# A hybrid layer on one core: feed-forward pieces placed ahead of the attention scores' second half, and the rank step spread through the search

## The chip, the cores and the metric

The kernel runs on one core of one Trainium2 chip. The metric is the device time in microseconds (us). The engines that matter are TensorE (PE, its weight loads PEld), VectorE (DVE), ScalarE (ACT) and GpSimd (POOL); SyncE (SP) issues the few DMAs. Each engine works through its own instruction stream in order, and the streams meet at semaphores.

## The reference, cut to what matters

Four sublayers follow one another on `x` of shape (2, 512, 256): a state-space mixer, a feed-forward, an attention, and the same feed-forward again, each behind a layer norm and with a residual sum. The change touches the attention and the feed-forward pieces that run inside it.

```python
# attention: 16 heads of 16, 4 prefix keys, top 64 of the scores of each query
scores = einsum('bhqd,bhkd->bhqk', q, k) / HEAD_DIM ** 0.5
scores = where(causal, NEG_INF, scores)
topk_vals, topk_idx = top_k(scores, 64)
masked = full(NEG_INF).at[topk_idx].set(topk_vals)
out = einsum('bhqk,bhkd->bhqd', softmax(masked), v)
# feed-forward: dense gelu(x W1 + b1 + low-rank part of expert e), mixed over the top 2 of 8 experts, then W2
```

So every query row needs its 64th largest score as a threshold. The kernel finds it without sorting.

## The kernel before

Batch and head work is cut into 32 groups, 16 for each of the two batches. A group is one tile of 128 queries with 4 heads. In the first 8 groups of a batch the query tile alternates between t=1 and t=2, in the last 8 between t=3 and t=0, and a group works on `(t+1)*128+4` keys. So the even groups of the second half are the widest (516 keys), the odd ones the narrowest (132).

A loop over steps k issues, on every engine, pieces of several groups in a fixed hand-written order (`LAG` is 4):

- TensorE: `scores(k+1)` in two pairs of heads, (0, 1) and (2, 3), which share two PSUM banks, so the second pair waits until VectorE has taken the first; `across_tail(k-4)`, which waits for VectorE's `mask_tails(k-4)`; `across(k-4)` in two pairs (scores turned round, with the mask added), where the second pair waits for ScalarE's exponents of the first; `burst(k)`; `tensor_slot` (below); `values(k-4)`, which wait for the exponents.
- `burst(k)` is a short run of matmuls into one PSUM bank: tails of scores for wide groups, the column sum `BAD` of flags of group k-3 (waits for the last rank op, L1842, or, for groups whose first rows have at most 64 keys (t=0), for GpSimd's `spare_few`, L1699), and a transpose of the heads of group k-5. `exchange(b, k)` on VectorE, first thing in its step k+1, waits for the burst, copies the flags and normalises.
- VectorE in step k: `exchange` of step k-1; `choose(k-4)`, a branch on the flags which seldom runs `general`, a slow exact search; `mask(k-4)` for four heads; `mask_tails(k-4)`; `take_scores(k+1)` for heads 0 and 1; `largest_below(k-2)` (the 16 largest candidates below a guessed threshold, in two pairs of heads, four passes each); `take_scores` for heads 2 and 3; a `vector_slot`. `find_rank(k-3)`, four small dependent ops (stages 0 to 3: L1828, L1834, L1840, L1842), picks the threshold from the candidates and ScalarE's count. In the kernel before it is interleaved with the four masks, one stage ahead of each.
- ScalarE in step k: `take_heads(k-5)` (after the values), counts `c1(k-1)` and `c0(k)`, `exponents(k-4)`, count `c2(k-2)`, and last a `scalar_slot`.
- GpSimd: small threshold steps between the counts, `negate`, `spare_few`, and its own slot.

The feed-forward run of the other batch is cut into numbered slots and rides in the same loop: `slot(b, k)` gives slot number `n = k - (16 b - 1) + 4`. Slots 4 to 11 each hold the hidden layer's piece f = n-4: `pe_slot(f-1, 1)`, `pe_base(f)`, `pe_slot(f, 0)` on TensorE; slot 12 is the last `pe_slot`; 13 to 16 are the `pe_ranks`, 18 to 21 the four `pe_down`. On ScalarE the slot of the same number runs the GELUs `act_gelu(f-1, 1)` and `act_gelu(f, 0)`, which wait for TensorE's pieces. `pe_slot(f-1, 1)` in turn waits for `act_gelu(f-1, 0)`, one slot before, and `pe_ranks` for the last GELU.

Before and after the full steps of a batch stand ramp steps (only scores and counts) and drain steps (no scores).

Of the kernel before, what the change touches and what calls it, by code (L numbers as in the profile page):

```python
# [974 lines left out]
def tensor_slot(F, pe, r, n):  # L975

    half = FT // 2
    if n == 0:
        F.pe_turn(pe, r)
    elif n == 1:  # L980
        F.pe_logits(pe, r)
    elif n == 2:
        F.pe_index(pe, r)
    elif n == 3:
        F.pe_weights(pe, r)
    elif n < FRONT + FT:
        f = n - FRONT
        if f:
            F.pe_slot(pe, r, f - 1, 1)
        F.pe_base(pe, r, f)  # L990
        F.pe_slot(pe, r, f, 0)
    elif n == FRONT + FT:
        F.pe_slot(pe, r, FT - 1, 1)
    elif n < 17:
        s, part = divmod(n - 13, 2)
        F.pe_ranks(pe, r, s, range(part * half, (part + 1) * half))
    elif 18 <= n < 22:
        F.pe_down(pe, r, n - 18)
# [47 lines left out]
def attention(nc, T, F, out):  # L1046
# [8 lines left out]
    with ExitStack() as ctx:  # L1055
# [128 lines left out]
        def place_of(g):  # L1184

            sizes, j = divmod(g % GPB, GPB // 2)
            odd, half = divmod(j // 2, KT)
            return g // GPB, ((1, 2), (3, 0))[sizes][j % 2], odd, half
# [23 lines left out]
        def scored(g):  # L1212
            return min(width(g), SEQ)
# [15 lines left out]
        def mine(b, g):  # L1229
            return b * GPB <= g < (b + 1) * GPB  # L1230
# [7 lines left out]
        def slot(b, k):  # L1238
            n = k - (b * GPB - 1) + FRONT
            return b + 1, n  # L1240

        @block.tensor
        def _(pe):
# [72 lines left out]
            def scores(g, us):  # L1316
                b, t, odd, half = place_of(g)
                mq, lo, top = odd * KT + half, t * P, scored(g)
                if g or us[0]:
                    pe.wait_ge(s_y, g * GH + us[0])  # L1320
                for u in us:
                    own = slice(u * SLOT, (u + 1) * SLOT)
                    pe.matmul(banks(g, u), qT[own, mq, t * P:(t + 1) * P], kT[own, half, 0:top], start=True,  # L1323
                              stop=False, skip_group_check=True)
                for u in us:
                    pe.matmul(banks(g, u)[:, lo:top], T.ident_b[:, :], T.mask_b[:, 0:top - lo], start=False,  # L1326
                              stop=True, skip_group_check=True).then_inc(s_sc, 1)
# [113 lines left out]
            for b in range(BATCH):  # L1441
                project(b)
                moments(b)
                for k in steps(b):
                    ahead, late = mine(b, k + 1), mine(b, k - LAG)
                    if ahead:
                        scores(k + 1, (0, 1))
                    if late:
                        across_tail(k - LAG)
                        across(k - LAG, (0, 1))  # L1450
                    if ahead:
                        scores(k + 1, (2, 3))
                    if late:
                        across(k - LAG, (2, 3))
                    if has_burst(b, k):
                        burst(b, k)
                    tensor_slot(F, pe, *slot(b, k))
                    if late:
                        values(k - LAG, (0, 1))
                        values(k - LAG, (2, 3))  # L1460
                for n in range(b * TPB, (b + 1) * TPB):
                    turn_tokens(n)
                for n in range(b * TPB, (b + 1) * TPB):
                    finish(n)
                pe.wait_ge(s_x, (b + 1) * TPB)
# [261 lines left out]
        def _(dve):  # L1727
# [92 lines left out]
            def find_rank(g, stage):  # L1820


                t, q = place_of(g)[1], g % 2
                shape = [P, GH, DEPTH - 1]
                if stage == 0:
                    dve.wait_ge(s_m16, (g + 1) * GH)
                    dve.wait_ge(s_c2, (g + 1) * GH)
                    ins = dve.tensor_tensor(place[:, :, :], rank[:, t, :].unsqueeze(1).to_broadcast(shape),  # L1828
                                            c2[:, q, :].unsqueeze(2).to_broadcast(shape), ALU.is_equal)
                    signal(ins)  # L1830
                dve.wait_ge(s_dve, done[0])
                if stage == 1:
                    for n in range(2):
                        ins = dve.tensor_tensor(picked[:, n, :, :], place[:, :, :], m16[:, q, :, n:n + DEPTH - 1],  # L1834
                                                ALU.mult)
                    signal(ins)
                elif stage == 2:
                    if g >= 2:
                        dve.wait_ge(s_mb, (g - 1) * GH)
                    signal(dve.tensor_reduce(thr[:, q, :, :], picked[:, :, :, :], AX_X, ALU.add))  # L1840
                elif stage == 3:
                    dve.scalar_tensor_tensor(bad[:, q, 0:GH], thr[:, q, 1, :], 0.0, thr[:, q, 0, :], ALU.max, ALU.is_ge,  # L1842
                                             accum_out=bad[:, q, GH:GH + 1]).then_inc(s_rank, 1)
# [101 lines left out]
            for b in range(BATCH):  # L1945
                dve.wait_ge(F.s_x, (b + 1) * TPB)
                norm.vector(dve, b)
                if b:
                    F.dve_norm(dve, 2)
                    F.dve_normed(dve, 2)  # L1950
                dve.wait_ge(s_one, 5)
                for t in range(TPB if b == 0 else 0):
                    link(dve.tensor_scalar(rank[:, t, :], T.iota16[:, 0:DEPTH - 1], 2.0,
                                           float((t + 1) * P + PRE - 2 * (TOPK - 1)), ALU.mult, ALU.add))
                for t in range(TPB):
                    dve.wait_ge(s_v, b * TPB + t + 1)
                    for half in range(KT):
                        cols = slice(half * P, (half + 1) * P)
                        ins = dve.tensor_tensor(
                            v[:, t, half, :, :, 0:AD].rearrange("p odd slot d -> p slot odd d"),  # L1960
                            ps[:, VB[t % 2], cols].rearrange("p (slot odd d) -> p slot odd d", slot=HPT, odd=2),
                            T.rows[:, R_BV + half * P:R_BV + (half + 1) * P].rearrange(
                                "p (slot odd d) -> p slot odd d", slot=HPT, odd=2), ALU.add)
                    ins.then_inc(s_vs, 1)
                if b:
                    vector_slot(F, dve, 2, 1)
                moments(b)
                for k in steps(b):
                    if k - 1 in steps(b) and has_burst(b, k - 1):
                        exchange(b, k - 1)  # L1970
                    if mine(b, k - LAG):
                        choose(k - LAG)
                    for u in range(GH):
                        if mine(b, k - 3):
                            find_rank(k - 3, u)
                        if mine(b, k - LAG):
                            mask(k - LAG, u)
                    if mine(b, k - LAG):
                        mask_tails(k - LAG)
                    if mine(b, k + 1) and apart(k + 1):  # L1980
                        place_tails(k + 1)
                    if mine(b, k + 1):
                        take_scores(k + 1, 0)
                        take_scores(k + 1, 1)
                    if mine(b, k - 2):
                        for us in ((0, 1), (2, 3)):
                            for stage in range(4):
                                largest_below(k - 2, us, stage)
                    if mine(b, k + 1):
                        take_scores(k + 1, 2)  # L1990
                        take_scores(k + 1, 3)
                    if mine(b, k + 1) and apart(k + 1):
                        join_tails(k + 1)
                    r, n = slot(b, k)
                    vector_slot(F, dve, r, n - 1)
                dve.wait_ge(s_sc, (b + 1) * GPB * GH)
                for t in range(TPB):
                    ins = dve.tensor_tensor(xa[:, t, :], T.x[:, b * TPB + t, :], T.rows[:, R_BO:R_BO + DM], ALU.add)
                link(ins)
                for n in range(b * TPB, (b + 1) * TPB):  # L2000
                    residual(n)
                dve.wait_ge(s_x, (b + 1) * TPB)
# [137 lines left out]
```

## Time and profile before

| | us |
|---|---|
| median of 3 runs (lowest to highest) | 1079.51 (1078.28 to 1082.76) |
| the profiled execution | 1077.45 |
| its span, first to last instruction | 1075.7 |
| first attention loop, roughly | 329 to 640 |
| second attention loop, roughly | 705 to 990 |

In a row of a timeline stand start (from the span's start), duration, engine, line, operation, what it writes and reads, shape and count; in brackets the idle time of the engine before it and who released it. A wait that has no releaser in the profile is marked "issue".

### The profile page before, as it was taken

How to read it: one execution, taken by the hardware profiler on the slowest of the kernel's cores; microseconds unless marked ns; L12 is line 12 of the kernel's file. 1: busy time of each engine (PE TensorE's matmuls, PEld its weight loads, DVE VectorE, ACT ScalarE, POOL GpSimd, SP SyncE). 2: the span in 40 equal slices, each digit the busy share in tenths (PEclk: the TensorE clock that was granted, in tenths of full speed). 3: DMA queues.
4: the chain of work that ended last, by engine and by line, in shares of the span. 5: the costliest groups of instructions: out<-in, count | busy, mean ns of one | idle time of the engine just before them, and what ended most of it. 6: DMA issues, size and time to landing. Idle time of an engine off the chain costs nothing. (4 is left out here: it accounts for less than half of the span.)

```text
span 1075.7 us, 14152 instructions
## 1 busy us (share of the span) xinstructions
PE 816.2 (76%) x4292; PEld 495.2 (46%) x4292; DVE 640.5 (60%) x2079; ACT 443.2 (41%) x1210; POOL 273.1 (25%) x752
## 2 busy tenths in 40 slices
PE   1857778599797677578668777876587987977899
PEld 0335435445663243244336654732344544655546
DVE  1636446343313887888888723328878888873333
ACT  0422333032133858446345432248378546543140
POOL 2124023221001633223322400026144333240030
PEclk9969789699898878667668888778668868888899
DMA  8000000000000000000000000000000000000000
GB/s 300 0 1 1 1 1 0 1 0 1 1 3 1 1 2 2 1 1 2 1 2 2 1 2 0 2 1 1 2 1 2 2 2 1 7 12 7 1 0 20
DMA packets 7114, 10.38 MB, mean 10 GB/s; under 512 B 1216, under 2 KB 5952, under 8 KB 7008
## 3 DMA queue, kind: packets, MB, share of 16 engines
q1 hardware_dynamic: 7008, 9.23, 2.5%
q8 instruction: 34, 0.56, 0.2%
q14 instruction: 72, 0.59, 0.2%
HBM read 8.13 MB, written 1.05 MB: 9 GB/s over the span
## 5 line engine op out<-in xcount | busy, mean ns | idle before, releaser
L1543 ACT ACTIVATE a_junk<-a_y,a_thr 128x516 bf16<-128x516 f32 (+3 forms) x384 | 211.0, 552 | 1.1 <-POOL a_thr L1653 1.1
L1771 DVE TENSOR_SCALAR_CACHE_REDUCE a_y<-ps,a_shift 128x260 f32<-128x260 f32 (+3 forms) x128 | 65.4, 548 | 59.9 <-PE ps L1326 50.2
L1557 ACT ACTIVATE a_prT<-ps 128x256 f32<-128x256 f32 (+3 forms) x128 | 53.0, 431 | 115.6 <-PE ps L1387 114.9
L1377 PE MATMUL ps<-a_qT,a_kT 32*128 32x128 f32 x640 | 70.6, 362 | 33.1 <-ACT a_prT L1557 33.1
L1323 PE MATMUL ps<-a_kT,a_qT 32*128 32x260 f32 (+3 forms) x256 | 66.6, 564 | 28.2 <-DVE a_y L1771 26.6
L1360 PE MATMUL ps<-a_qT,a_k_end 128*16 128x128 f32 x64 | 15.0, 324 | 89.6 <-DVE a_mt L1895 86.8
L844 POOL TENSOR_TENSOR f_aT<-f_aT,f_wT 128x512 f32<-128x512 f32 x32 | 42.3, 1330 | 149.0 <-ACT f_aT L831 149.0
L1377 PEld LDWEIGHTS ps<-a_qT,a_kT 32*128 32x128 f32 x640 | 54.9, 244 | 45.8 <-ACT a_prT L1557 39.5
L770 PE MATMUL ps<-f_tm,b1l 128*128 128x512 f32 x128 | 72.5, 680 | 0.0
L1543 ACT ACTIVATION_READ_ACCUMULATOR a_junk<-a_y,a_thr 128x1 f32 x384 | 72.2, 188 | 0.0
L761 PE MATMUL ps<-xnT,w 128*128 128x512 f32 x128 | 69.0, 671 | 0.6 <-ACT f_aT L831 0.6
L778 PE MATMUL ps<-f_aT,w2a 128*128 128x512 f32 x128 | 65.1, 663 | 1.6 <-ACT f_aT L831 1.6
L1809 DVE SCALAR_TENSOR_TENSOR a_below<-a_y,a_thr 128x260 f32<-128x260 f32 (+3 forms) x128 | 64.8, 547 | 0.0
L793 PE MATMUL ps<-w2a,f_aT 128*128 128x256 f32 x256 | 64.5, 410 | 0.0
L1659 POOL TENSOR_SCALAR a_w<-a_c 128x4 f32<-128x4 f32 x32 | 9.9, 310 | 205.3 <-ACT a_junk L1543 205.3
L1816 DVE MATCH_REPLACE8 a_below<-a_m,a_below 128x260 f32<-128x260 f32 (+3 forms) x128 | 60.4, 479 | 0.0
L831 ACT ACTIVATE f_aT<-ps,cols 128x512 f32<-128x512 f32 x64 | 42.5, 687 | 38.9 <-PE ps L770 38.6
L793 PEld LDWEIGHTS ps<-w2a,f_aT 128*128 128x128 f32 x256 | 53.5, 213 | 8.8 <-issue 1.0
L1814 DVE MAX8 a_m<-a_below 128x8 f32<-128x260 f32 (+3 forms) x128 | 56.8, 485 | 0.0
L1818 DVE MAX8 a_m<-a_below 128x8 f32<-128x260 f32 (+3 forms) x128 | 56.6, 483 | 0.0
L1888 DVE TENSOR_SCALAR a_mb<-a_y,a_thr 128x260 bf16<-128x260 f32 (+3 forms) x128 | 49.5, 391 | 4.5 <-issue 3.5
L1385 PE MATMUL ps<-ident_b,a_nh 128*128 128x256 bf16 (+3 forms) x128 | 50.5, 399 | 0.0
(275 smaller groups left out, 1644.2 us busy)
## 6 DMA issues: line engine op xcount, KB each, us to landing
w2a<-in_w2a SPq DMA_DIRECT2D x1, 1536.0 KB, 13.8
w_in<-in_w_in SPq DMA_DIRECT2D x1, 1288.0 KB, 8.8
x<-in_x SPq DMA_DIRECT2D x1, 1024.0 KB, 5.2
w<-in_w SPq DMA_DIRECT2D x1, 1024.0 KB, 11.4
out<-x SPq DMA_DIRECT2D x8, 128.0 KB, 1.7
w_out<-in_w_out SPq DMA_DIRECT2D x1, 512.0 KB, 9.8
b1l<-in_b1l SPq DMA_DIRECT2D x1, 512.0 KB, 12.1
wq<-in_wq SPq DMA_DIRECT2D x1, 512.0 KB, 9.1
```

The lines of the kernel that those rows point to most:

```text
L761: pe.matmul(self.hidden_bank(r, f), T.w1[:, k, f * P:(f + 1) * P], xT[:, k, :], start=(k == 0), stop=False, skip_group_check=True)
L770: pe.matmul(self.hidden_bank(r, f), T.b1l[:, f * P:(f + 1) * P], self.tm[:, s, :], start=False, stop=True, skip_group_check=True).then_inc ...
L778: last = pe.matmul(T.ps[:, bank, :], T.w2a[:, f, DM:DM + P], self.aT[:, s, f, :], start=(f == 0), stop=(f == FT - 1))
L793: pe.matmul(out, self.aT[:, 0, f, cols], T.w2a[:, f, 0:DM], start=(f == 0), stop=False)
L1323: pe.matmul(banks(g, u), qT[own, mq, t * P:(t + 1) * P], kT[own, half, 0:top], start=True, stop=False, skip_group_check=True)
L1377: pe.matmul(ps[:, TB[u % 2], j * P:(j + 1) * P], kT[own, half, j * P:(j + 1) * P], qT[own, mq, t * P:(t + 1) * P], start=(j == 0), stop=Fa ...
L1543: act.activation(junk[:, u % 2, 0:width(g)], y[:, g % YR, u, 0:width(g)], ACT.Sign, bias=bias(u), scale=-1.0, accum_out=out[:, g % 2, u:u ...
L1771: dve.tensor_scalar(y[:, g % YR, u, 0:scored(g)], banks(g, u), shift[:, t, h:h + 1], None, ALU.add, ALU.max, accum_out=ymax[:, g % YR, u:u ...
L1809: dve.scalar_tensor_tensor(z, yu, thr2[:, q, u:u + 1], yu, ALU.is_lt, ALU.mult).then_inc(s_low, 1)
L1814: dve.max(m16[:, q, u, 0:8], z).then_inc(s_low, 1)
L1816: dve.match_replace(z, m16[:, q, u, 0:8], z, SENT).then_inc(s_low, 1)
L1818: dve.max(m16[:, q, u, 8:16], z).then_inc(s_m16, 1)
```

## The change

Two orders are changed; no operation is added or removed. On TensorE, `tensor_slot` moves from behind the burst to behind the first pair of scores. On VectorE, the four stages of `find_rank(k-3)` move from between the masks: stage 0 behind the first half of the search, stage 1 behind the second half, stage 2 behind it, ahead of `take_scores(k+1, 2)`, and stage 3 between the last two `take_scores`.

```diff
                     if ahead:
                         scores(k + 1, (0, 1))
+                    tensor_slot(F, pe, *slot(b, k))
                     if late:
                         across_tail(k - LAG)
                         across(k - LAG, (0, 1))
...
                     if has_burst(b, k):
                         burst(b, k)
-                    tensor_slot(F, pe, *slot(b, k))
                     if late:
                         values(k - LAG, (0, 1))
...
                     for u in range(GH):
-                        if mine(b, k - 3):
-                            find_rank(k - 3, u)
                         if mine(b, k - LAG):
                             mask(k - LAG, u)
...
                         for us in ((0, 1), (2, 3)):
                             for stage in range(4):
                                 largest_below(k - 2, us, stage)
+                            if mine(b, k - 3):
+                                find_rank(k - 3, us[0] // 2)
+                    else:
+                        for stage in range(2 if mine(b, k - 3) else 0):
+                            find_rank(k - 3, stage)
+                    if mine(b, k - 3):
+                        find_rank(k - 3, 2)
                     if mine(b, k + 1):
                         take_scores(k + 1, 2)
+                    if mine(b, k - 3):
+                        find_rank(k - 3, 3)
+                    if mine(b, k + 1):
                         take_scores(k + 1, 3)
```

## Rows read from the trace of the kernel before

**Rows 1.** Attention loops: length; busy PE, PEld, DVE, ACT, POOL; granted clock; DMA share, GB/s.
```profile
329.00:640.00 311.00, 225.70 (x1433) 131.33 (x1435) 234.19 (x794) 162.60 (x505) 96.40 (x322) 0.75 0.01 1
...
705.00:990.00 285.00, 221.88 (x1418) 129.04 (x1418) 212.53 (x738) 161.43 (x503) 97.68 (x320) 0.78 0.01 3
```
**Rows 2.** Waits of VectorE, second loop: total us, times, longest.
```profile
DVE a_y L1771 <- PE ps L1326: 26.9, 12, 5.1
DVE a_flags L1867 <- PE ps L1349: 16.3, 6, 9.2
DVE a_place L1828 <- ACT a_junk L1543: 14.1, 11, 1.6
```
**Rows 3.** Waits of TensorE, second loop.
```profile
PE ps L1360 <- DVE a_mt L1895: 30.7, 8, 13.5
```
**Rows 4.** What L1771 waits for, 430 to 580 us: total us, times.
```profile
  PE ps L1326: 4.0, 3
```
**Rows 5.** What L1771 waits for, 805 to 926 us.
```profile
  PE ps L1326: 8.2, 5
```
**Rows 6.** Timeline of VectorE, steps 22 and 23.
```profile
788.89 0.14 DVE L1867 COPY a_flags<-ps 1x5 f32<-1x5 f32 x1
...
790.91 0.22 DVE L1828 TENSOR_TENSOR a_place<-a_rank,a_c 128x60 f32<-128x60 f32 x1 [1.53 <-ACT a_junk L1543]
...
792.88 0.17 DVE L1895 TENSOR_TENSOR a_mt<-a_mb,a_nh 128x16 bf16<-128x16 bf16 x1
795.33 0.62 DVE L1771 TENSOR_SCALAR_CACHE_REDUCE a_y<-ps,a_shift 128x388 f32<-128x388 f32 x1 [2.27 <-PE ps L1326]
...
804.65 0.15 DVE L1867 COPY a_flags<-ps 1x5 f32<-1x5 f32 x1 [0.62 <-PE ps L1349]
```
**Rows 7.** Timeline of TensorE, the same stretch.
```profile
788.20 1.92 PE L770 MATMUL ps<-f_tm,b1l 128*128 128x512 f32 x2
...
792.83 1.10 PE L1396 MATMUL ps<-a_prT,a_v 128*32 128x128 f32 x24
...
795.15 0.39 PE L1360 MATMUL ps<-a_qT,a_k_end 128*16 128x128 f32 x2
...
795.59 0.71 PE L1377 MATMUL ps<-a_qT,a_kT 32*128 32x128 f32 x8
...
797.85 0.29 PE L1326 MATMUL ps<-mask_b,ident_b 128*128 128x132 bf16 x2
801.21 1.23 PE L1377 MATMUL ps<-a_qT,a_kT 32*128 32x128 f32 x8 [3.06 <-ACT a_prT L1557]
...
804.01 0.20 PE L1346 MATMUL ps<-a_bad,ones 128*1 128x5 f32 x2
```
**Rows 8.** Timeline of ScalarE, the same stretch.
```profile
787.91 0.49 ACT L1557 ACTIVATE a_prT<-ps 128x384 f32<-128x384 f32 x1 [0.47 <-PE ps L1387]
...
790.83 1.28 ACT L831 ACT_TABLE_LOAD   x1
792.12 1.51 ACT L831 ACTIVATE f_aT<-ps,cols 128x512 f32<-128x512 f32 x2
```
**Rows 9.** Timeline of TensorE, first ramp step of the second batch.
```profile
705.98 1.24 PE L1323 MATMUL ps<-a_kT,a_qT 32*128 32x260 f32 x4 [3.79 <-DVE a_y L1771]
```
**Rows 10.** Timeline of TensorE, step 29.
```profile
910.62 0.61 PE L1360 MATMUL ps<-a_qT,a_k_end 128*16 128x128 f32 x2 [3.97 <-DVE a_mt L1895]
...
917.05 5.14 PE L793 MATMUL ps<-w2a,f_aT 128*128 128x256 f32 x16
```
**Rows 11.** Timeline of VectorE, step 29.
```profile
915.85 0.73 DVE L1771 TENSOR_SCALAR_CACHE_REDUCE a_y<-ps,a_shift 128x512 f32<-128x512 f32 x1
```
**Rows 12.** Windows of steps 21 and 22, columns as in rows 1.
```profile
772.20:788.90 16.70, 15.05 (x90) 8.03 (x89) 13.78 (x43) 12.77 (x36) 6.94 (x20) 0.70 0.00 1
788.90:804.60 15.70, 12.63 (x89) 7.57 (x88) 11.22 (x44) 12.43 (x36) 5.97 (x20) 0.83 0.01 2
```
**Rows 13.** Timeline of GpSimd, a step with a group of few keys.
```profile
975.66 0.51 POOL L1696 TENSOR_SCALAR a_thr<-a_thr,tab 128x4 f32<-128x4 f32 x1 [3.29 <-DVE a_bad L1842]
```

## The prediction, written before the changed kernel ran

> **What bounds it now.** I read the busy time by stage first. In the two attention loops (329 to 640 and 705 to 990 us) TensorE is busy 225.7 of 311 and 221.9 of 285 us, VectorE 234.2 and 212.5; ScalarE has room [rows 1]. Neither of the two big engines is full, so the loops are set by waits between them, and by whichever is later in a step. The waits of VectorE come next: in the second loop it waits 26.9 us for scores (L1771 behind L1326), 16.3 us for the flags (L1867 behind the last matmul of the burst), and 14.1 us in 11 pieces before L1828 [rows 2]. These last are 1.28 us each; next to the same gap without a releaser (about 1.2 us after the branch in `choose`) almost nothing of it is ScalarE. TensorE waits 30.7 us for the mask tails (L1360 behind L1895), 13.5 of them in one step, where VectorE runs its fallback `general` [rows 3]. Of the score waits, 4.0 us (3 waits) and 8.2 us (5 waits) stand in the later, full steps of the loops [rows 4, 5].
>
> The timelines of step 22 show one round. VectorE ends the flags exchange, branches, and masks from 790.91; `mask_tails` starts at 792.88 and then VectorE idles 2.27 us, because TensorE ran its feed-forward piece (788.20 to about 792.8) and the values before the next scores [rows 6, 7]. On ScalarE the exponents end at 788.40, four counts follow, then a table load (790.83) and two GELUs, done at 793.63 [rows 8]. At the next exchange VectorE waits 0.62 us for the burst [rows 6].
>
> **The change, part by part.** A step k issues the scores of group k+1, masks and values of k-4, search of k-2, rank of k-3.
>
> *The piece goes ahead of `across_tail`.* It leaves the stretch between burst and scores. So the first score pair no longer waits behind it: of the 12.2 us of score waits in full steps [rows 4, 5] I leave a quarter, two of eight, for second score pairs, which the piece now delays: **-9.2**. In the four ramp steps of a batch the piece runs while VectorE takes the first pair: TensorE's wait of 3.79 us at 705.98 is filled [rows 9], but each later pair is uncovered by some 0.4 us, three times, so about 2.5 a batch: **-5.0** (0 to -6).
>
> It now stands before the second score pair and before the exponents' input. Where the VectorE step is short this shows. In step 29 the piece is a down projection of 5.14 us; there TensorE now waits 3.97 us for the mask tails, and VectorE takes the second pair at 915.85 with no wait [rows 10, 11]. But those 3.97 us exist only because TensorE ran ahead; after the change it can't, since the burst waits for the rank (below). I take 2 us in each of steps 13 and 29: **+4** (1 to 7). Step 24 has a lesser case (ranks behind the last GELU): **+1** (0 to 2).
>
> *The GELU comes too late for the piece.* The piece of step k begins with `pe_slot(f-1, 1)`, which waits for the GELU of f-1, and ScalarE issues that GELU last in step k-1, after the exponents and four counts. Before, a whole round lay between. After, TensorE needs it as soon as the values and first scores are out. From rows: the burst gives way at 788.20, the GELUs are done at 793.63, 5.4 us later; values and first scores take 792.83 to 795.15, 2.3 us: TensorE stands some 3 us [rows 7, 8]. Behind it are queued across, the second scores and the burst, and VectorE waits for both. The round then is a serial loop: 5.4, the piece 4.6 (788.20 to 792.83), mask tails, first half of across and second scores 3.0 (795.15 to 798.14, upper clock) to 5.0 (lower: L1377 took 0.71 against 1.23), second half of across 2.8 (801.21 to 804.01), burst 0.4 [rows 7]: 16.2 to 18.2, and some 1.5 more where the masked group is three key tiles wide instead of two. Middle, over both widths: 17.95. Steps 21 and 22 took 16.7 and 15.7 before [rows 12]; so 1.75 is lost a step, in the steps where GELU pieces meet a full step without a fallback: 5, 6, 21, 22. **+7** (0 if the wait is covered, 13 if the loop runs at the lower clock).
>
> *The rank moves.* No work goes; its ops no longer stand between the masks, so mask tails come some 0.8 us earlier and the burst's input about a whole search later. The pairing with masks hid their latencies; L1828 at 790.91 to `mask_tails` is 2.0 us for nine ops [rows 6]. Spread, two of the four still follow one another: I put 0.1 us a step on 24 steps, **+2.4** (0 to 4.5). The burst must now wait for the rank; behind it on TensorE stand the values and the next first scores, and ScalarE's copy of the heads and VectorE's exchange wait for these. Between rank and exchange on VectorE there are a score (0.62) and sometimes a feed-forward op, against some 0.6 of flags matmul and transpose (804.01 to the flags at 804.65): covered, mostly [rows 6, 7]. For groups with few keys GpSimd's `spare_few` stands between: 0.51 us and a second op after the rank [rows 13], with handovers some 0.9. Uncovered in steps 14, 16, 30, 32: **+3.6** (1 to 5.6). The steady flags waits such as the 0.62 us go: **-1** (0 to -1.6).
>
> The rank's own wait for ScalarE's last count falls inside the search: nothing. No DMA moves.
>
> *Drain.* With no scores to issue, the piece no longer precedes the values; values, heads and the next across come earlier in two steps of each batch, worth 1 us each against VectorE's waits for flags, the bulk of the 16.3 [rows 2, 6]: **-4** (0 to -6).
>
> Sum: -9.2 - 5.0 + 4 + 1 + 7 + 2.4 + 3.6 - 1 - 4 = -1.2. The profiled execution took 1077.45 us (span 1075.7), so 1076.3; the median of the runs, 1079.51, lies 2.1 above that execution, so **1078** on the median's scale.
>
> A row on the clock: across's L1377 took 0.71 us after unbroken work and 1.23 after a wait of 3.06 us; the granted clock averages 0.75 and 0.78 in the loops [rows 1, 7]. I hold it there, because the stall only moves from mask tails to GELU and rank. The Trainium skill, "TensorE: Matmul & The Clock Gate", Part 1, says that the lower level is the default and activity releases the throttle; the trace agrees with 0.71 against 1.23. By that rule, filling waits with matmuls would itself make the other matmuls faster, which is the third rival.
>
> **Rivals.** (1) *The GELU is in time, and TensorE always keeps ahead.* For it: ScalarE is busy 161.4 of 285 us [rows 1]. Against it: its order is fixed in program. Then +7 goes, most of steps 13, 24 and 29 (4), and waits for scores in steps 5, 6 and 22 (2.27 in one [rows 6]; 3 in all): 14 less, **1064**. (2) *Slower: the GELU loop decides more.* Place: from burst to `pe_slot`, in steps 5 to 8 and 21 to 24. The loop's longer end, 18.2 and 19.7, lies 2.75 above 16.2: in each of eight steps that makes 22 instead of the 8 of GELU and step 24 together, 14 more: **1092**; with the loop only half as far, 1085. It decides once TensorE stands over some 4 us a step at the piece. For it: no slack on ScalarE between the exponents and GELU [rows 8]. Against it: a step with a fallback hides it. (3) *The clock rises.* If the first half of across falls from 2.4 to 1.4 us and the piece from 4.6 to 3.8 in the six steps where TensorE is late (four with GELUs, two with down projections), 1.8 each, 11 less: **1067**. (4) *The move does nothing*, as the piece stands in front of waits as before: within 1 us of 1079.5, part of the forecast's class.
>
> **Chances.** Within 0.5% (5.4 us of the median, about what a measurement of this kernel can tell from no change): the forecast and rival 4, 0.42. Faster: rivals 1 and 3, 0.26 and 0.09. Slower: rival 2, 0.23. The forecast's own range is 1074 to 1085. The 8-in-10 range has to take in the middle of both sides: **1063 to 1089**, with about 0.1 left out at each end.
>
> **What would show it.** Score waits at L1771 in full steps fall to about 3 us in all, or that part is wrong. TensorE's waits for mask tails stay only where a fallback ran. In their place TensorE waits at L770 for the GELU (L831), some 2.5 to 3 us in steps 5, 6, 21 and 22; if there is none, rival 1 holds. L1346 waits for L1842 in long steps, and for L1699 in steps 14, 16, 30, 32. Steps 13 and 29 are longer by about 2. If the granted clock of the loops rises above 0.82, rival 3 works. The instruction gaps of 1.2 us that no releaser explains may shift by a few, which no part here counts.

## The result, and the profile after

| | us |
|---|---|
| before, median of 19 runs | 1078.23 (1074.25 to 1087.14) |
| after, median of 19 runs | 1067.13 (1062.83 to 1086.37) |
| ratio, 95% interval | 0.9902 (0.9873 to 0.9930) |
| profiled execution of after, and its span | 1063.5, 1061.7 |

The change made the kernel 1.0% faster. The time lies inside the range (1063 to 1089), but below the forecast of 1078 and outside its own range (1074 to 1085); the forecast's class, within 0.5%, was the wrong one. Of the 19 runs of after, ten took 1063 to 1067 us, four some 1073, three some 1076 and two, at the lowest granted clock (0.806), 1086; the ratio leaves these two out.

The windows of the two loops and of steps 21 and 22 after, columns as in [rows 1]; they answer to [rows 1, 12].

```profile
329.00:632.00 303.00, 219.26 (x1413) 127.55 (x1411) 235.66 (x792) 161.78 (x502) 96.87 (x321) 0.76 0.01 1
701.00:976.00 275.00, 214.62 (x1413) 124.48 (x1412) 213.02 (x738) 161.76 (x503) 98.40 (x321) 0.80 0.01 4
764.70:779.80 15.10, 13.89 (x79) 7.23 (x77) 12.99 (x42) 11.15 (x30) 6.31 (x20) 0.72 0.01 2
779.80:793.70 13.90, 11.04 (x94) 6.35 (x98) 12.50 (x44) 12.60 (x36) 6.42 (x18) 1.00 0.00 1
```

VectorE's work is the same; TensorE's own is shorter (225.7 to 219.3 and 221.9 to 214.6 us) at a granted clock of 0.76 and 0.80 instead of 0.75 and 0.78. Steps 21 and 22, which the prediction lengthened by 1.75 each, got 1.6 and 1.8 us shorter. In step 22 TensorE held the upper level throughout (1.00).

The waits of VectorE and, below them, of TensorE in the second loop after (us, times, longest), for [rows 2, 3]:

```profile
DVE a_y L1771 <- PE ps L1326: 20.3, 12, 4.8
DVE a_mb L1888 <- issue: 18.4, 16, 1.2
DVE a_flags L1867 <- PE ps L1349: 14.3, 6, 8.1
```
```profile
PE ps L1346 <- POOL a_bad L1699: 14.5, 3, 5.3
PE ps L1360 <- DVE a_mt L1895: 14.0, 4, 7.3
PE ps L1346 <- DVE a_bad L1842: 13.1, 5, 5.3
PE ps L1323 <- DVE a_y L1771: 8.1, 5, 3.7
PE ps L770 <- ACT f_aT L831: 6.5, 3, 2.8
PE ps L1377 <- ACT a_prT L1557: 2.5, 5, 0.7
```

TensorE's wait for the mask tails has halved. A new one has come that is larger than all others: 27.6 us in the burst, L1346, which waits for the late rank. The gap after the branch in `choose` has moved from L1828 to the first mask, L1888, as "issue".

The same answer by steps. A step k runs from one flags copy (L1867) to the next in VectorE's timeline, in the profiled executions:

| stretch | before | after | difference | predicted |
|---|---|---|---|---|
| the two ramps | 95.63 | 87.47 | -8.2 | -5.0 |
| steps 5, 6, 21, 22 | 64.52 | 57.11 | -7.4 | +7 |
| other full steps | 261.56 | 254.54 | -7.0 | -9.2 |
| steps 13, 29 | 21.40 | 26.45 | +5.0 | +4 |
| step 24 | 13.97 | 15.32 | +1.4 | +1 |
| steps 14, 16, 30, 32 | 65.99 | 66.47 | +0.5 | +3.6 |
| steps 15, 17, 18, 31, 33, 34 | 68.79 | 67.23 | -1.6 | -4 |
| between the loops | 66.83 | 70.51 | +3.7 | 0 |

With -0.4 ahead of the loops this is the span's -14.0. (The +2.4 and -1 of the prediction were spread over all steps, and some of the -9.2 belongs to steps 5, 6 and 22.)

### The profile page after: what moved, and what is told of

It reads as the page before. It is cut to its first block and busy times, and to the rows that moved or that the text cites. A ratio compares the mean times of both kernels' runs of the same rounds, so it can differ in the third digit from the quotient of the medians.

```text
span 1061.7 us, 14182 instructions
## 1 busy us (share of the span) xinstructions
PE 810.7 (76%) x4292; PEld 491.6 (46%) x4292; DVE 642.6 (61%) x2079; ACT 443.9 (42%) x1210; POOL 274.5 (26%) x752
## 5 line engine op out<-in xcount | busy, mean ns | idle before, releaser
L1771 DVE TENSOR_SCALAR_CACHE_REDUCE a_y<-ps,a_shift 128x260 f32<-128x260 f32 (+3 forms) x128 | 67.5, 550 | 45.3 <-PE ps L1326 35.1
L1323 PE MATMUL ps<-a_kT,a_qT 32*128 32x260 f32 (+3 forms) x256 | 69.8, 571 | 17.4 <-DVE a_y L1771 15.6
L770 PE MATMUL ps<-f_tm,b1l 128*128 128x512 f32 x128 | 72.5, 680 | 12.1 <-ACT f_aT L831 12.1
L778 PE MATMUL ps<-f_aT,w2a 128*128 128x512 f32 x128 | 70.4, 709 | 2.8 <-ACT f_aT L831 2.6
L1377 PE MATMUL ps<-a_qT,a_kT 32*128 32x128 f32 x640 | 62.6, 330 | 5.1 <-ACT a_prT L1557 5.0
L761 PE MATMUL ps<-xnT,w 128*128 128x512 f32 x128 | 65.9, 645 | 0.5 <-ACT f_aT L831 0.5
L1888 DVE TENSOR_SCALAR a_mb<-a_y,a_thr 128x260 bf16<-128x260 f32 (+3 forms) x128 | 42.1, 392 | 39.4 <-issue 39.4
L793 PE MATMUL ps<-w2a,f_aT 128*128 128x256 f32 x256 | 64.4, 409 | 0.0
L1814 DVE MAX8 a_m<-a_below 128x8 f32<-128x260 f32 (+3 forms) x128 | 56.8, 485 | 0.0
L1377 PEld LDWEIGHTS ps<-a_qT,a_kT 32*128 32x128 f32 x640 | 48.8, 219 | 16.5 <-ACT a_prT L1557 9.9
L1360 PE MATMUL ps<-a_qT,a_k_end 128*16 128x128 f32 x64 | 14.2, 310 | 53.5 <-DVE a_mt L1895 52.6
L1346 PE MATMUL ps<-a_bad,ones 128*1 128x5 f32 x64 | 6.2, 168 | 56.8 <-DVE a_bad L1842 32.1
L778 PEld LDWEIGHTS ps<-f_aT,w2a 128*128 128x128 f32 x128 | 28.6, 232 | 38.3 <-issue 33.4
## 6 DMA issues: line engine op xcount, KB each, us to landing
b1l<-in_b1l SPq DMA_DIRECT2D x1, 512.0 KB, 12.2
```

What stands on the lines that cost most here:

```text
L761: pe.matmul(self.hidden_bank(r, f), T.w1[:, k, f * P:(f + 1) * P], xT[:, k, :], start=(k == 0), stop=False, skip_group_check=True)
L770: pe.matmul(self.hidden_bank(r, f), T.b1l[:, f * P:(f + 1) * P], self.tm[:, s, :], start=False, stop=True, skip_group_check=True).then_inc ...
L778: last = pe.matmul(T.ps[:, bank, :], T.w2a[:, f, DM:DM + P], self.aT[:, s, f, :], start=(f == 0), stop=(f == FT - 1))
L793: pe.matmul(out, self.aT[:, 0, f, cols], T.w2a[:, f, 0:DM], start=(f == 0), stop=False)
L1377: pe.matmul(ps[:, TB[u % 2], j * P:(j + 1) * P], kT[own, half, j * P:(j + 1) * P], qT[own, mq, t * P:(t + 1) * P], start=(j == 0), stop=Fa ...
L1771: dve.tensor_scalar(y[:, g % YR, u, 0:scored(g)], banks(g, u), shift[:, t, h:h + 1], None, ALU.add, ALU.max, accum_out=ymax[:, g % YR, u:u ...
```

## Experiments

Twelve kernels ran, every ratio against the kernel before on the same chip. Five of them make, with the kernel before and the full change (piece ahead, rank late), a table of the two moves, the piece in rows and the rank in columns:

| | rank between the masks | early | middle | late |
|---|---|---|---|---|
| piece behind the burst | 1 | 0.9965 | | 1.0369 |
| piece ahead | 0.9733 | 0.9672 | 0.9734 | 0.9902 |

**The piece alone (e1).** The full change without its late rank; against the full change, cut:

```diff
-                            if mine(b, k - 3):
-                                find_rank(k - 3, us[0] // 2)
...
                     for u in range(GH):
+                        if mine(b, k - 3):
+                            find_rank(k - 3, u)
                         if mine(b, k - LAG):
                             mask(k - LAG, u)
```

> Only the feed-forward piece is moved ahead of the mask tails; the rank step stays between the masks. Theory A (the gain is the piece's: first scores no longer stand behind it, ramp steps shorten, TensorE is busy where it waited): nearly the whole gain remains, ratio to the kernel before 0.987 to 0.992, ramps of 44 us again, steps 5, 6, 21 and 22 about 1.5 to 2 us shorter than before; by the prediction's own terms for the rank (+2.4 and +3.6) it is even up to 6 us faster than the full change, in steps 14, 16, 30 and 32 above all. Rival B (the two moves need each other: the mask tails must come earlier, so that TensorE does not stand behind the piece): under half of the gain remains, ratio 0.995 or more, and TensorE's waits for mask tails (L1360) stay near the 87 us of before instead of the 53 us of the full change.

Measured: 1051.24 us, ratio 0.9733 (0.9693 to 0.9773), a larger gain than either theory gave it. Undoing half of the change makes it 16 us faster. TensorE's waits over the whole execution (us, times, longest):

```profile
PE ps L1360 <- DVE a_mt L1895: 69.0, 11, 21.3
...
PE ps L1346 <- POOL a_bad L1699: 0.5, 2, 0.3
```

In the full change L1346 waits 56.8 us in all, here 0.5. Steps 13 and 29 take 11.05 and 10.48 us, as before (10.93 and 10.48), though the rank piece and the down projection stand ahead of the second score pair here too. Steps 5, 6, 21 and 22 got 3.3 us shorter together, not the 6 to 8 of theory A.

**The rank alone (e2).**

```diff
                         scores(k + 1, (0, 1))
-                    tensor_slot(F, pe, *slot(b, k))
...
                         burst(b, k)
+                    tensor_slot(F, pe, *slot(b, k))
```

> Only the rank step is spread through the search; the feed-forward piece stays behind the burst. Theory A: no gain or a small loss, ratio 0.999 to 1.005 (the prediction's +2.4 and +3.6, less 1 for the steady flags waits and some for mask tails that come 0.8 us earlier), ramps as before (48 us), first-score waits of VectorE as before (about 50 us in all). Rival B: the rank's place carries half of the gain or more, ratio 0.995 or less, by mask tails that come 0.8 us earlier in 24 steps.

Measured: 1119.1 us, ratio 1.0369 (1.0329 to 1.0409): a loss that neither theory had. Steps 25 and 26 in the timelines, TensorE above, VectorE below:

```profile
880.96 6.00 PE L778 MATMUL ps<-f_aT,w2a 128*128 128x512 f32 x8
886.89 1.10 PE L1396 MATMUL ps<-a_prT,a_v 128*32 128x128 f32 x24
...
900.94 0.19 PE L1346 MATMUL ps<-a_bad,ones 128*1 128x5 f32 x2 [4.23 <-DVE a_bad L1842]
901.06 0.48 PE L1349 MATMUL ps<-ident,a_ohT 128*128 128x128 f32 x1
901.33 5.19 PE L778 MATMUL ps<-f_aT,w2a 128*128 128x512 f32 x6
```
```profile
888.96 0.35 DVE L1771 TENSOR_SCALAR_CACHE_REDUCE a_y<-ps,a_shift 128x132 f32<-128x132 f32 x1 [4.72 <-PE ps L1326]
...
900.72 0.16 DVE L1842 SCALAR_TENSOR_TENSOR a_bad<-a_thr 128x4 f32<-128x4 f32 x1
```

TensorE stands 4.23 us at the burst until the rank (L1842) ends. Only then come the piece (6.00 us in the step before), the values and the first scores, and VectorE waits 4.72 us for these. So the two engines take turns: the rank is late for TensorE, and the scores are then late for VectorE. Its score waits come to 81.3 us in all, against 50.2 before.

**The rank early (e5), and in the middle (e8), with the piece ahead.** The early one, cut; the calls of the late rank go:

```diff
                     if mine(b, k + 1):
-                        take_scores(k + 1, 0)
-                        take_scores(k + 1, 1)
...
+                    for u in range(3):
+                        if mine(b, k - 3):
+                            find_rank(k - 3, u)
+                        if u < 2 and mine(b, k + 1):
+                            take_scores(k + 1, u)
...
                                 largest_below(k - 2, us, stage)
+                                if us[0] + stage == 0 and mine(b, k - 3):
+                                    find_rank(k - 3, 3)
```

> The full change, but the rank's four ops are spread over the first two takes of scores and the first pass of the search (one op, a take, one op, a take, one op, a pass, one op): the mask tails still come ahead of the rank, but the rank ends a whole search earlier. Theory R (what the full change loses against the piece alone, 1067 against 1051, is TensorE's wait in the burst for the late rank, 57 us at L1346): these waits all but vanish, and the time is that of the piece alone or better, 1044 to 1053, ratio 0.968 to 0.977; steps 21 and 22 keep the 15.2 and 13.8 us of the full change, since the mask tails are early. Rival I (the loss is the pairing: rank ops between the masks cost nothing, elsewhere they cost their latency): 1058 to 1066, with no waits at L1346.

The middle one puts a stage ahead of each pass of the search's second half:

```diff
                             for stage in range(4):
+                                if us[0] == 2 and mine(b, k - 3):
+                                    find_rank(k - 3, stage)
                                 largest_below(k - 2, us, stage)
```

> The full change with a half dose: the rank's four ops stand ahead of the four passes of the search's second half, so the rank ends a quarter of the search and one take of scores before where the full change ends it. Theory R (the cost grows with the lateness of the rank's last op): TensorE's waits at L1346 fall from 57 us to 20 to 35, and the time lies between the early rank and the full change, 1052 to 1062, ratio 0.976 to 0.985. Rival I (place does not matter as long as the ops are spread): 1047 to 1051 like the early rank; or 1067 like the full change, if the cost were only that the rank stands outside the masks.

Measured: early 1043.86 us, 0.9672 (0.9628 to 0.9716); middle 1051.02 us, 0.9734 (0.9687 to 0.9781). For the early rank theory R holds, but for steps 21 and 22, which took 14.46 and 15.34 us and not 15.2 and 13.8. TensorE's waits at L1346, in the middle kernel (a profiled execution of 1058.45 us):

```profile
PE ps L1346 <- DVE a_bad L1842: 21.9, 9, 5.1
...
PE ps L1346 <- POOL a_bad L1699: 17.6, 6, 4.0
```

That is 39.5 us, with 56.8 for the late rank and none listed for the early one; the times are 1051, 1067 and 1044. So the order is the one of theory R, but the sizes are not in step: 39.5 us of waits go with 7 us over the early rank, 17.3 more with 16 more. The middle waits are above the band expected (20 to 35), the time below it (1052 to 1062), at the edge of rival I's, and its interval overlaps that of the early rank. What is shown is that the late rank costs against both others; how the cost grows with lateness is not.

**The early rank alone (e9).** The edit of the early rank, with the piece back behind the burst.

> The fourth corner: the early rank of the earlier run, with the feed-forward piece left behind the burst. Theory R (only a rank that ends after TensorE reaches the burst costs; spread early it costs nothing): like the kernel before or up to 6 us faster, since the mask tails come 0.8 us earlier, ratio 0.994 to 1.001, no waits at L1346 for L1842. Rival I (the spread itself costs, apart from its lateness): slower, ratio 1.005 or more. Either way the piece's move is then worth 28 to 36 us with this rank, as it was 27 with the rank between the masks.

Measured: 1077.05 us, 0.9965 (0.9941 to 0.9988), with no wait at L1346 for L1842. Theory R holds: the early rank is as spread as the late one and costs nothing. In shares of the time before, the piece's move is worth 2.7% with the rank between the masks, 2.9% with it early, 4.7% with it late; the late rank costs 3.7 to 4.0% behind the old order of TensorE and 1.7 to 2.3% behind the new one.

**The piece ahead in the ramps only (e10).**

```diff
                         scores(k + 1, (0, 1))
+                    if slot(b, k)[1] < 8:
+                        tensor_slot(F, pe, *slot(b, k))
...
-                    tensor_slot(F, pe, *slot(b, k))
+                    if slot(b, k)[1] >= 8:
+                        tensor_slot(F, pe, *slot(b, k))
```

> The kernel before, with the piece ahead only in the four ramp steps of each batch and behind the burst everywhere else; the rank as before. The prediction's ramp term says -5.0 (0 to -6); the trace of the full change shows 48.1 to 43.7 and 48.5 to 44.4 us, which would make -8.5, ratio 0.992. If the ramps' gain were given back in the first full step, within 2 us of before, ratio 0.998 or more.

Measured: 1068.37 us, 0.9900 (0.9880 to 0.9920). By the timelines the ramps give 10.3 us and full steps and drains give none of it back. TensorE's granted clock in the second ramp is 0.87 (before 0.82).

**GELU ahead of the count (e3), in the full change and (e6) with the early rank.**

```diff
+                    scalar_slot(F, act, *slot(b, k))
                     if mine(b, k - 2):
                         act.wait_ge(s_thr2, k - 1)
                         count(k - 2, lambda u: thr2[:, k % 2, u:u + 1], c2, s_c2, s_rank)
-                    scalar_slot(F, act, *slot(b, k))
```

> The full change, and ScalarE issues its feed-forward GELUs ahead of the count c2(k-2) instead of behind it. The waits of TensorE's piece for the GELU in steps 5, 6, 21 and 22 (1.1 to 2.8 us each, some 13 us in all with step 20 and 24) should fall by about 0.5 us each or more. Theory A (the wait for the GELU lies on the path, as the prediction's term of the GELU loop says): 3 to 6 us faster than the full change, ratio to the kernel before 0.985 to 0.988. Rival B (the loop is not set by the GELU: TensorE has slack there): within 2 us of the full change, the steps keep their 13 to 15 us; if the later count holds up the rank, 1 to 3 us slower.

> The kernel with the early rank of the run beside it, and ScalarE's GELUs issued ahead of the count c2(k-2). Theory A (TensorE's wait for the GELU, 2 to 3 us at L770 in steps 6, 7, 22 and 23, lies on the path once the rank no longer covers it): these waits fall by 2 us each and the time by 2 to 5 us against the run beside it. Rival B (the wait for the GELU is slack): within 1.5 us of it; or slower, if the rank then waits for the later count (L1828 behind L1543).

Measured: 1064.56 us, 0.9851 (0.9813 to 0.9889) in the full change, whose interval overlaps it; with the early rank 1034.66 us, 0.9597 (0.9548 to 0.9646), 9.2 us below the early rank alone, timed beside it on the same chip. In the full change the waits at L770 fall from 12.1 to 0.9 us, and those at L1346 rise from 56.8 to 64.4: the late rank takes most of what the GELU gives. Once the rank is early, the GELU is on the path, by the medians for more than the 2 to 5 us expected (the two intervals just touch): steps 6, 22 and 24 fall from 16.46, 15.34 and 15.85 to 12.60, 13.19 and 12.32. This kernel, 4.0% below the one before and 3.0% below the full change, is the best of all.

**Two slots back behind the burst (e4).**

```diff
-                    tensor_slot(F, pe, *slot(b, k))
+                    down = slot(b, k)[1] in (13, 18)
+                    if not down:
+                        tensor_slot(F, pe, *slot(b, k))
...
+                    if down:
+                        tensor_slot(F, pe, *slot(b, k))
```

> The full change, but the pieces of slots 13 and 18 (first rank piece and first down projection, in steps 8, 13, 24 and 29) stay behind the burst. The full change lost 3.7 us in step 29, 1.4 in step 13 and 1.4 in step 24. Theory A (the piece ahead of the second score pair is what lengthens these steps): they fall back to 10.5, 10.9 and 14.0 us, and 4 to 6.5 us are won on the full change, ratio to the kernel before 0.984 to 0.987. Rival B (the loss is the later burst, since the rank now comes late): steps 13 and 29 stay at 12 us or more and at most 2 us are won; the next step may lose what this one wins.

Measured: 1074.11 us, 0.9940 (0.9902 to 0.9979). Rival B: steps 13 and 29 stay at 12.23 and 12.20 us, and steps 14 and 30 go from 16.94 and 17.07 to 19.88 and 21.23. With the late rank alone (e2) steps 13 and 29 take 12.20 and 11.58 us, in the full change 12.30 and 14.15. So the late rank lengthens these steps; the piece's place, which adds nothing by itself (e1), adds some 2 us to it in step 29.

**Waits filled with idle matmuls: in the kernel before (e7), and with the early rank (e11).**

```diff
                         scores(k + 1, (2, 3))
+                    if k in (5, 6, 15, 22, 23, 31):
+                        pe.wait_ge(s_ob, bursts(b, k) - 1)
+                        for n in range(20):
+                            pe.matmul(ps[:, OB, 3 * P:4 * P], T.ident_b[:, :], T.ident_b[:, :], start=True, stop=True,
+                                      skip_group_check=True)
```

> The kernel before, with twenty 128x128 bf16 matmuls more whose result nobody reads, in steps 5, 6, 15, 22, 23 and 31, between the second score pair and the second half of across, where TensorE waited 2.3 to 3.4 us for the exponents; the computation is that of the kernel before. It asks what a filled wait is worth by itself. Clock theory (idle TensorE loses its upper clock, and that is a good part of what the piece gives back): the second half of across (L1377) falls from 1.2 to 0.7 us for eight, the masks behind it likewise, and each of the six steps gets 0.7 to 1.4 us shorter: ratio 0.992 to 0.996. Theory A (the waits that the move removes are the gain, not the clock): within 1.5 us of the kernel before, ratio 0.999 to 1.002.

In the other kernel thirty-two such matmuls stand ahead of `tensor_slot` in steps 5, 6, 22 and 24.

> The piece ahead and the early rank, and ahead of the piece in steps 5, 6, 22 and 24 thirty-two 128x128 bf16 matmuls whose result nobody reads, some 2 us in the wait for the GELU. Clock theory (after a wait of 2.8 us the piece of step 6 ran at the lower level, 6.4 us instead of the 4.0 that it took after a wait of 2.1 in the full change): the piece takes 3.8 to 4.2 us, steps 6 and 22 fall by 1.5 to 2.4 us each, and the time by 3 to 6. Wait theory (the lateness of the GELU is the cost, whatever the clock): steps 6, 22 and 24 stay within 0.5 us, as does the sum within 2.

Measured: 1080.81 us, 1.0011 (0.9986 to 1.0036) in the kernel before, so nothing by itself. The level did follow the fill: in five of the six steps the second half of across ran at the upper level, in step 6 behind a fill of 1.28 us and a wait of 1.95 instead of a wait of 3.06,

```profile
418.48 0.71 PE L1377 MATMUL ps<-a_qT,a_kT 32*128 32x128 f32 x8 [1.95 <-ACT a_prT L1562]
```

where it took 1.23 before. The six steps got 4.4 us shorter together (step 6 0.7, step 5 hardly), but the profiled execution took 7.4 us longer between the loops, where nothing is changed, and the median does not fall. So the clock theory has its steps and not its time. With the early rank 1037.88 us, 0.9628 (0.9606 to 0.9650), timed apart from the unfilled 0.9672; steps 6, 22 and 24 fell by 3.2, 1.7 and 2.5 us. Step 6 of TensorE, unfilled and filled:

```profile
402.71 2.08 PE L770 MATMUL ps<-f_tm,b1l 128*128 128x512 f32 x2 [2.84 <-ACT f_aT L831]
404.58 3.62 PE L761 MATMUL ps<-xnT,w 128*128 128x512 f32 x4
```
```profile
398.51 3.39 PE L1451 MATMUL ps<-ident_b 128*128 128x128 bf16 x32
401.75 1.08 PE L770 MATMUL ps<-f_tm,b1l 128*128 128x512 f32 x2
402.66 1.88 PE L761 MATMUL ps<-xnT,w 128*128 128x512 f32 x4
```

Unfilled, the piece behind the GELU wait runs at the lower level (3.62 us for four matmuls), filled at the upper (1.88). The whole piece takes 3.65, 3.70 and 3.70 us in steps 6, 22 and 24, instead of 6.43, 5.40 and 6.75. In step 22 it begins as late in the step as before (4.96 us against 5.04), so the 1.7 us that this step gains are the clock's; in steps 6 and 24 it also begins 1.25 and 1.0 us sooner, since the GELU too came sooner. So the clock theory holds in these steps, and the GELU wait costs there mostly by the clock: of the 9.5 us that they gain with the GELU first (e6), the fill gives 7.3 with the GELU where it was. For the sum this is not shown, since the two kernels ran apart and their intervals overlap.

**The early rank in the drain alone (e12).** The full change, with the edit of the early rank under `if not mine(b, k + 1)`.

> The full change, with the early rank in the drain steps alone (steps without new scores); the full steps keep the late rank. In all four kernels with the late rank so far the stretch from the last flags of the first loop to the first scores of the second took 70.4 to 70.7 us, against 66.7 to 66.8 in the undisturbed ones without it. Theory R (the late rank also holds the drain): this stretch falls to 66.8, steps 15 to 18 and 31 to 34 get 1 to 4 us shorter in all, and the time is 1058 to 1062, ratio 0.981 to 0.986. Rival (the drain is late because the full steps end late in another state, not because of its own rank): 70.5 again, and within 2 us of the full change's 1067.

Measured: 1067.96 us, 0.9914 (0.9885 to 0.9942): the time is the rival's, and theory R's misses. Steps 16 to 18 did fall from 39.47 to 35.33 us, but steps 32 to 34 did not, and the sum shows nothing of it. The 72.28 us between the loops are neither theory's, in a profiled execution of 1073.67 us; what the trace shows of that stretch is told below.

## Why the prediction came out where it did

**Two errors of opposite sign.** That the time lies in the range is in part luck. The terms of the piece come to -9.2 - 5.0 + 4 + 1 + 7 - 4 = -6.2 (-10.2 without the +4, which needs the late rank); alone it gave -27.1. The terms of the rank come to +5; it cost 16 us with the piece ahead and 41 with the piece behind. In e1's profiled execution, 24.5 us shorter, the piece gives 7.1 us in the ramps, 3.3 in steps 5, 6, 21 and 22, 9.6 in other full steps, 4.4 in the drain, and 3.4 in steps 14, 16, 30 and 32, where it had no term; 2.7 are lost ahead of the loops, where nothing is changed. So the size of the ramps, of the score waits and of the drain was about right, and the largest error in the piece is the GELU loop, +7.

**The step that failed** for the rank is "covered, mostly", on the burst that waits for the rank. It was priced with 2.4 for the ops, 3.6 for `spare_few` and -1 for the flags, +5 in all; measured, it costs 16 us (1067.1 against 1051.2 with the rank where it was; 10.5 between the two profiled executions, 3.7 of them between the loops, by another way). The prediction named the waits at L1346, compared two chains between rank and exchange, 0.62 against 0.6, and saw what stands behind the burst, but gave it no price outside steps 13 and 29. TensorE reaches the burst up to 5.8 us before the rank. In step 30 it waits for `spare_few` (the 0.9 of the prediction), which itself only comes at the end of the search:

```profile
922.76 0.19 PE L1346 MATMUL ps<-a_bad,ones 128*1 128x5 f32 x2 [5.26 <-POOL a_bad L1699]
```

VectorE's own flags wait behind it is only 0.92 us, which is the price that I had put. The rest falls due a step later. Steps 28 and 29, where the burst had waited 4.7 us for L1699, TensorE above and VectorE below, for [rows 10, 11]:

```profile
891.27 2.79 PE L1396 MATMUL ps<-a_prT,a_v 128*32 128x128 f32 x32
...
894.58 1.91 PE L1323 MATMUL ps<-a_kT,a_qT 32*128 32x512 f32 x3
896.42 0.39 PE L1326 MATMUL ps<-mask_b,ident_b 128*128 128x128 bf16 x2
896.61 5.02 PE L793 MATMUL ps<-w2a,f_aT 128*128 128x256 f32 x16
```
```profile
896.87 0.75 DVE L1771 TENSOR_SCALAR_CACHE_REDUCE a_y<-ps,a_shift 128x512 f32<-128x512 f32 x1 [1.71 <-PE ps L1326]
...
904.70 0.75 DVE L1771 TENSOR_SCALAR_CACHE_REDUCE a_y<-ps,a_shift 128x512 f32<-128x512 f32 x1 [1.87 <-PE ps L1326]
```

After that wait values and scores run at the lower level, 5.5 us from 891.27 to 896.81, and the VectorE step is short (132 keys masked), so it waits 1.71 us for the first pair and 1.87 for the second behind the piece. The sum of steps 13 and 29, +5.0, was forecast as +4, for the piece's place once the burst waits for the rank. That is borne out: the piece alone has +0.1, the late rank alone +2.4.

**The GELU loop, +7.** The wait came where it was put, 2.5 to 3 us forecast in each step: 2.84 us at L770 in step 22, but 1.1, 2.1 and 1.2 in steps 5, 6 and 21, and 2.4 in steps 7 and 23. The chain around it is the one forecast, with two terms too long. Step 22 of TensorE after, for [rows 7]:

```profile
784.96 1.12 PE L770 MATMUL ps<-f_tm,b1l 128*128 128x512 f32 x2 [2.84 <-ACT f_aT L831]
785.92 1.88 PE L761 MATMUL ps<-xnT,w 128*128 128x512 f32 x4
...
789.02 0.71 PE L1377 MATMUL ps<-a_qT,a_kT 32*128 32x128 f32 x8
...
791.60 0.71 PE L1377 MATMUL ps<-a_qT,a_kT 32*128 32x128 f32 x8
...
793.16 0.19 PE L1346 MATMUL ps<-a_bad,ones 128*1 128x5 f32 x2
```

I had taken 4.6 for the piece and 2.8 for the second half of across from [rows 7]; they took 3.6 (784.96 to 788.59) and 1.5 (791.60 to 793.1), and the step 13.83, where the forecast's lower end was 16.2. The 2.8 was taken behind a wait of 3.06 us for the exponents, at the lower level (1.23 for eight at L1377, now 0.71); this wait has gone, because the piece now fills the time in which ScalarE is busy with its counts. The prediction held the clock at its mean and named the other case as rival 3. The term is not fixed, though: in the kernel with the early rank in the drain the same step with the same wait ran so,

```profile
794.51 2.08 PE L770 MATMUL ps<-f_tm,b1l 128*128 128x512 f32 x2 [2.84 <-ACT f_aT L831]
796.38 3.62 PE L761 MATMUL ps<-xnT,w 128*128 128x512 f32 x4
```

and took 16.53 us, 0.8 longer than before: the sign of the term hangs on the level. Over steps 5, 6, 21 and 22 the change is -7.4 in the full change (the term's range was 0 to 13), -3.3 with the piece alone, -1.1 in that kernel.

**The others.** *Ramps*: -8.2 instead of -5.0, measured alone 10 to 11; the loss of 0.4 a pair that I allowed was too much. *Score waits in full steps*: right in size for the piece alone, where 3.3 us of waits at L1771 are left in full steps (forecast 3); in the full change 9.5 are, 6.8 of them in steps that have none with the piece alone. The 12.2 us left out steps 5, 6 and 22, which hold 5.3 more. *Step 24*: right. *Drain*: -1.6 instead of -4 (-4.4 with the piece alone), and 3.7 us more between the loops. Behind the first masks of that stretch VectorE shows, before and after:

```profile
636.62 0.17 DVE L1895 TENSOR_TENSOR a_mt<-a_mb,a_nh 128x16 bf16<-128x16 bf16 x1
```
```profile
630.53 0.17 DVE L1895 TENSOR_TENSOR a_mt<-a_mb,a_nh 128x16 bf16<-128x16 bf16 x1 [1.48 <-issue]
```

A gap of 1.48 us that no releaser explains has come between masks and mask tails. TensorE then waits 2.35 us at L1360 instead of 0.93, and the granted clock of the next stretch (16 us from the flags on) is 0.79 instead of 1.00. The gap, 1.46 to 1.48 us, stands there in all six kernels whose full steps have the late or the middle rank, also where the drain's rank is early (there with a clock of 0.62), and in none of the eight others; behind the second loop no kernel has it. So the drain's rank does not make it; what it is stays open. *Rival 1* (1064) had the GELU in time, and it was late. *Rival 2*'s loop decides in single steps of the kernel with the early rank. *Rival 3* has the time (1067), but only in part the way: its gain in the steps of the GELU is there, steps 13 and 29 got longer, and its sign did not come, the loops' clock stayed under 0.82.

## What to carry to other kernels

Cost a later producer by what stands behind the consumer's wait on its engine, and follow it into the next step; the wait that the other engine shows at the same moment (0.92 us here) can be a small part of it. When two reorderings come together, price and run each alone: here one gained 2.7%, the other lost 3.7%, and their sum looked like a small success; the errors of the forecast cancelled in the same way. Durations taken from a trace in which an engine idles are not those that it has when it is kept busy; put the term at both clock levels and let its sign be open if they differ.

## What the runs showed of the hardware

The same code between the loops (norms, projections, moments) took 66.7 us in some executions and 72 to 77 in others, among kernels with an early rank too. The same part of it, in the kernel before and in the one with the middle rank, and below it 24 us of the latter, columns as in [rows 1]:

```profile
669.51:693.00 23.49, 18.81 (x137) 15.99 (x136) 8.04 (x32) 7.02 (x19) 0.00 (x0) 0.89 0.01 3
```
```profile
657.24:687.00 29.76, 26.66 (x138) 23.95 (x137) 8.09 (x32) 7.02 (x19) 0.00 (x0) 0.64 0.01 2
670.00:694.00 24.00, 24.00 (x119) 24.00 (x120) 9.04 (x21) 3.53 (x6) 0.99 (x3) 0.50 0.00 1
```

The part took 6.3 us longer there, and in the last row TensorE is busy all of 24 us and is granted the lower level (0.50) all the while. And a wait of the same 2.84 us was followed by the upper level in one execution and the lower in another, as shown above. The Trainium skill, "TensorE: Matmul & The Clock Gate", Part 1, says that the point of the change varies from run to run; the two step-22 rows agree. By its rule that activity releases the throttle, 24 us of busy TensorE should have run at the upper level; the row of 24 us differs, and the measurement decides.
